# Both norms' deviations together in attention, first gate of the second feed-forward in the score banks, last block maxima scaled on VectorE

## The diff under test

Four things are edited. In attention steps 2 to 5 the deviations of both norms (attention's sequences 4 to 7, the second feed-forward's 0 to 3) are counted by one set of four GpSimd operations over 8 columns, in part 1 of the step; before, the second feed-forward's norm was counted in part 0 and attention's in part 1. ScalarE's first half of `x_normalise` goes from part 1 to part 2 of each step. The first gate of the second feed-forward is written to the score banks `b_s`, after the last scores, and its silu reads them; the pieces of its step 0 are woven otherwise into the last attention step. `SCALED` goes from 6 to 5, so the scales of sequence 5 are counted in step 1 of the second feed-forward. Of the first feed-forward's pairs, 11 to 15 have their maxima scaled by VectorE.

```diff
-    SCALED = 6
+    SCALED = 5
+    JOINT = 4
...
+            def joint(self, n):
+                return self.first_joint <= n < self.first_joint + JOINT
...
+        def h_down_by_gpsimd(n):
+            return n < 2*B-5
...
-        ffn_norm = LayerNorm("ffn_norm")
-        att_norm = LayerNorm("att_norm")
+        ffn_norm = LayerNorm("ffn_norm", 1, B)
+        att_norm = LayerNorm("att_norm", 0, 4)
...
             weights("table for feed-forward")
-            attend(B, B, (0, 1, 2))
+            weights("first gate of feed-forward")
             last(0, 0, False, (0,))
+            attend(B, B, (0,))
+            attend(B, B, (1,))
+            attend(B, B, (2,))
+            last(0, 0, False, (1,))
+            last(0, 0, False, (2,))
             attend(B, B, (3,))
-            last(0, 0, False, (1, 2, 3))
+            last(0, 0, False, (3,))
...
+        def gate_bank(n):
+            return b_s if n == PAIRS * B else b_g
...
+            def both_inv_std(q):
+                for norm in (att_norm, ffn_norm):
+                    pool.wait_ge(norm.s_mean_var, norm.first_joint + q + 1)
+                    pool.wait_ge(norm.s_rows, norm.first_joint + q)
+                g.tensor_tensor(both_var_eps[:, :, :], both_mean_var[:, :, :, 1],
+                                eps[:, :].rearrange("p (w t) -> p w t", w=2), ALU.add).then_inc(s_both_var, 1)
+                g.tensor_tensor(both_nmean[:, :, :], both_mean_var[:, :, :, 0],
+                                minus_one[:, :].rearrange("p (w t) -> p w t", w=2), ALU.mult).then_inc(s_both_var, 1)
+                pool.wait_ge(s_both_var, 2 * q + 1)
+                g.tensor_tensor(both_rstd[:, :, :], both_var_eps[:, :, :],
+                                minus_half[:, :].rearrange("p (w t) -> p w t", w=2), ALU.pow).then_inc(s_both_rstd, 1)
+                pool.wait_ge(s_both_var, 2 * q + 2)
+                pool.wait_ge(s_both_rstd, 2 * q + 1)
+                g.tensor_tensor(both_nmean_rstd[:, :, :], both_nmean[:, :, :], both_rstd[:, :, :],
+                                ALU.mult).then_inc(s_both_rstd, 1)
...
-                        if start and pair(2 * k - 1):
+                        if start and pair(2 * k - 1) and h_down_by_gpsimd(2 * g - 1):
                             h_down(2 * g - 1, 1, k == 1)
...
-                        if start and seq(k):
+                        if start and seq(k) and h_down_by_gpsimd(2 * g):
                             h_down(2 * g, 0, k == 0)
...
-                if ahead(k - 2) and 0 in parts:
+                joint = seq(k - 2) and att_norm.joint(b + 2)
+                if ahead(k - 2) and 0 in parts and not joint:
                     inv_std(ffn_norm, B + b - 2, False)
+                if joint and 1 in parts:
+                    both_inv_std(b - 2)
+                elif seq(k + 2) and 1 in parts:
+                    inv_std(att_norm, b + 2, k == -2)
...
-                if ahead(k - 3) and 3 in parts:
+                if 0 <= k - 3 < SCALED and 3 in parts:
                     pool.wait_ge(s_xsum, B + b - 3)
                     x_quotient(B + b - 3, (k - 3) % 2)
...
-                s.activation(sg[:, j, :, :], b_g[:, :, 0:F], ACT.Silu).then_inc(s_silu, 1)
+                s.activation(sg[:, j, :, :], gate_bank(n)[:, :, 0:F], ACT.Silu).then_inc(s_silu, 1)
...
-                    if i == 1 and ahead(k - 2):
+                    if i == 2 and ahead(k - 2):
                         act.wait_ge(s_xv, B + b - 3)
                         x_normalise(B + b - 2, b - 2, k % 2, (0, 1))
...
+                    if pair(2 * k - 1) and not h_down_by_gpsimd(2 * g - 1):
+                        h_down(2 * g - 1, 1, k == 1)
...
+                    if seq(k) and not h_down_by_gpsimd(2 * g):
+                        h_down(2 * g, 0, k == 0)
...
-                    if i == 1 and ahead(k - 3):
+                    if i == 1 and 0 <= k - 3 < SCALED:
                         x_largest(B + b - 3, (k - 3) % 2)
...
+                elif piece == "first gate of feed-forward":
+                    gate(PAIRS * B, 0, B, 0, "scores")
...
+                elif bank == "scores":
+                    pe.wait_ge(s_nmax, 4 * B)
...
-                    last = t_.matmul(b_g[:, t, 0:F], xqT[:, par, c * P:(c + 1) * P], wguT[:, 0, :], start=True, stop=True)
+                    last = t_.matmul(gate_bank(n)[:, t, 0:F], xqT[:, par, c * P:(c + 1) * P], wguT[:, 0, :], start=True, stop=True)
```

More of the change, by code:

```diff
@@ L64, in macaron_kernel @@
         above = sb("above", [P, T * P])
-        minus_half = sb("minus_half", [P, T])
-        minus_one = sb("minus_one", [P, T])
-        eps = sb("eps", [P, T])
+        minus_half = sb("minus_half", [P, 2 * T])
+        minus_one = sb("minus_one", [P, 2 * T])
+        eps = sb("eps", [P, 2 * T])
         round_base = sb("round_base", [P, 1])
@@ L211, in w_rows, with __init__ @@
             return WR if m < 2 else P
+        both_mean_var = sb("both_mean_var", [P, 2, T, 2])
+        both_nmean = sb("both_nmean", [P, 2, T])
+        both_var_eps = sb("both_var_eps", [P, 2, T])
+        both_rstd = sb("both_rstd", [P, 2, T])
+        both_nmean_rstd = sb("both_nmean_rstd", [P, 2, T])
+        s_both_var = sem("both_var_ready")
+        s_both_rstd = sem("both_rstd_math")
         class LayerNorm:
-            def __init__(self, name):
+            def __init__(self, name, which, first_joint):
                 self.stats = sb(f"{name}_stats", [P, T, 6])
[L218 to L222, removed]
+                self.mean_var = both_mean_var[:, which, :, :]
+                self.nmean = both_nmean[:, which, :]
+                self.var_eps = both_var_eps[:, which, :]
+                self.rstd = both_rstd[:, which, :]
+                self.nmean_rstd = both_nmean_rstd[:, which, :]
+                self.first_joint = first_joint
                 self.s_stats = sem(f"{name}_stats_done")
@@ L227, in __init__, with alone, wait_rstd @@
                 self.s_rows = sem(f"{name}_rows_ready")
+            def joint(self, n):
+                return self.first_joint <= n < self.first_joint + JOINT
+            def alone(self, n):
+                return n if n < self.first_joint else n - JOINT
+            def wait_rstd(self, eng, n):
+                if self.joint(n):
+                    eng.wait_ge(s_both_rstd, 2 * (n - self.first_joint) + 2)
+                else:
+                    eng.wait_ge(self.s_rstd, 2 * self.alone(n) + 2)
+        def h_down_by_gpsimd(n):
+            return n < 2*B-5
         def h_largest_done(n):
-            return n + 1 if n < PAIRS * B else 2 * n + 1 - PAIRS * B
+            return n + 1 if h_down_by_gpsimd(n) else 2 * n + 1 - (2*B-5)
         def wait_h_down(eng, n):
-            if n < PAIRS * B:
-                eng.wait_ge(s_hdown, n + 1)
-            else:
-                eng.wait_ge(s_hmath, 2 * n + 2 - PAIRS * B)
-        ffn_norm = LayerNorm("ffn_norm")
-        att_norm = LayerNorm("att_norm")
+            if h_down_by_gpsimd(n):
+                eng.wait_ge(s_hdown, n + 1 - 0)
+            else:
+                eng.wait_ge(s_hmath, h_largest_done(n) + 1)
+        ffn_norm = LayerNorm("ffn_norm", 1, B)
+        att_norm = LayerNorm("att_norm", 0, 4)
         block = ctx.enter_context(nc.Block())
@@ L457, in inv_std @@
                     pool.wait_ge(norm.s_rows, n)
[L458 to L461, removed]
+                g.tensor_tensor(norm.var_eps, norm.mean_var[:, :, 1], eps[:, 0:T], ALU.add).then_inc(norm.s_var, 1)
@@ L462, in inv_std @@
+                g.tensor_tensor(norm.nmean, norm.mean_var[:, :, 0], minus_one[:, 0:T], ALU.mult).then_inc(norm.s_var, 1)
+                pool.wait_ge(norm.s_var, 2 * norm.alone(n) + 1)
+                g.tensor_tensor(norm.rstd, norm.var_eps, minus_half[:, 0:T],
                                 ALU.pow).then_inc(norm.s_rstd, 1)
-                pool.wait_ge(norm.s_var, 2 * n + 2)
-                pool.wait_ge(norm.s_rstd, 2 * n + 1)
-                g.tensor_tensor(norm.nmean_rstd[:, :], norm.nmean[:, :], norm.rstd[:, :],
+                pool.wait_ge(norm.s_var, 2 * norm.alone(n) + 2)
@@ L466, in inv_std @@
+                pool.wait_ge(norm.s_rstd, 2 * norm.alone(n) + 1)
+                g.tensor_tensor(norm.nmean_rstd, norm.nmean, norm.rstd,
                                 ALU.mult).then_inc(norm.s_rstd, 1)
+            def both_inv_std(q):
[13 more added lines that the diff above has]
+                                ALU.mult).then_inc(s_both_rstd, 1)
@@ L468, in an_normalise @@
             def an_normalise(b):
-                pool.wait_ge(att_norm.s_rstd, 2 * b + 2)
-                g.tensor_tensor(an_scaled[:, :, :], tiles(b), att_norm.rstd[:, :].unsqueeze(2).to_broadcast([P, T, D]),
+                att_norm.wait_rstd(pool, b)
+                g.tensor_tensor(an_scaled[:, :, :], tiles(b), att_norm.rstd.unsqueeze(2).to_broadcast([P, T, D]),
                                 ALU.mult).then_inc(s_anscaled, 1)
@@ L473, in an_normalise @@
```

(30 more changed lines are left out.)

## The computation

```python
x = x + 0.5 * ffn(layernorm(x))
x = x + attention(layernorm(x))        # causal, one head of 128, softmax
x = x + 0.5 * ffn(layernorm(x))

def fp4_quant_dequant(x):              # blocks of 16 along the last axis
    scale = maximum(max(abs(xb)) / 6.0, 1e-12)
    idx = searchsorted(_MID, abs(xb / scale))
    return _GRID[idx] * sign(xb) * scale
def fp4_linear(x, w):
    return fp4_quant_dequant(x) @ fp4_quant_dequant(w).T
def ffn(x):                            # width 352, the weights shared by both parts
    h = silu(fp4_linear(x, w_gate)) * fp4_linear(x, w_up)
    return fp4_linear(h, w_down)
```

## Baseline

| what | before |
|---|---|
| time, median of 3 | 273.27 us (272.75 to 273.39) |
| time of the profiled execution | 273.19 us |
| its span | 271.4 us |
| TensorE matmul busy | 238.0 us, 88% |
| VectorE busy | 222.3 us, 82% |
| GpSimd busy | 208.6 us, 77% |
| ScalarE busy | 177.0 us, 65% |
| granted TensorE clock, mean | 0.987 of full |

### Its profile

The page is one execution under the profiler, slowest core; times in us unless marked ns, Lnnn a source line. Parts: engine busy times, 40 slices in busy tenths (PEclk is TensorE's granted clock), DMA queues, the critical chain, the costliest instruction groups (busy, mean ns, idle before and its releaser), DMA issues.

```text
span 271.4 us, 4966 instructions
## 1 busy us (share of the span) xinstructions
PE 238.0 (88%) x1419; PEld 183.6 (68%) x1419; DVE 222.3 (82%) x593; ACT 177.0 (65%) x382; POOL 208.6 (77%) x290
## 2 busy tenths in 40 slices
PE   0492879999999799999999999969789899899995
PEld 0471557787787677887788766845458568668685
DVE  3776999999999766627789997877999898987883
ACT  2545576786786464865679887983757758756562
POOL 4666689999999988635667899727788898896681
PEclk9999599999999999999999999999999999999999
DMA  7800000000000000000000000000000010110104
GB/s 174 243 0 1 0 2 2 0 2 1 0 2 1 0 4 0 0 4 0 0 4 1 0 2 0 5 1 0 0 0 18 24 39 10 32 39 2 39 0 117
DMA packets 7424, 5.24 MB, mean 19 GB/s; under 512 B 294, under 2 KB 6630, under 8 KB 7398
## 3 DMA queue, kind: packets, MB, share of 16 engines
q1 hardware_dynamic: 6822, 4.56, 6.1%
q10 hardware_dynamic: 576, 0.38, 0.6%
HBM read 2.83 MB, written 2.10 MB: 18 GB/s over the span
## 4 chain that ended last, share of the span: by engine, by line
PE 38%; POOL 18%; DVE 17%; issue 15%; ACT 9%; DMA 1%; DVEq 0%; POOLq 0%; ACTq 0%
PE b_d L1330 7%; POOL hq L525 6%; PE b_s L1373 5%; PE b_g L1281 4%; PE b_u L1291 4%; POOL h_v L506 3%; PE b_g L1305 3%; PE b_g L1400 3%; DVE hid L938 2%; ACT xn L649 2%; PE b_u L1387 2%; PE b_x L1438 2%; DVE h_amax L942 2%; POOL resid L533 2%; PE b_g L1242 2%
## 5 line engine op out<-in xcount | busy, mean ns | idle before, releaser
L506 POOL TENSOR_TENSOR h_v<-hid,h_inv 128x704 f32<-128x704 f32 x31 | 43.0, 1387 | 11.3 <-DVE h_inv L960 10.5
L1330 PE MATMUL b_d<-wdT,hqT 128*128 128x128 f32 x372 | 50.3, 277 | 0.5 <-ACT hqT L717 0.5
L1281 PE MATMUL b_g<-wguT,xqT 128*128 128x352 f32 x128 | 45.9, 481 | 5.4 <-ACT hqT L717 2.6
L525 POOL TENSOR_TENSOR hq<-h_ngrid,h_nscale 128x352 f32<-128x352 f32 x63 | 48.2, 786 | 2.4 <-DVE h_ngrid L989 1.9
L1330 PEld LDWEIGHTS b_d<-wdT,hqT 128*128 128x128 f32 x372 | 45.9, 191 | 2.9 <-ACT resid L722 0.7
L1291 PE MATMUL b_u<-wguT,xqT 128*128 128x352 f32 x128 | 44.0, 466 | 0.5 <-DVE hid L938 0.5
L717 ACT ACTIVATE hqT<-b_g 128x384 f32<-128x384 f32 x64 | 27.8, 485 | 10.9 <-PE b_g L1305 10.9
L938 DVE TENSOR_TENSOR hid<-sg,b_u 128x704 f32<-128x704 f32 x32 | 28.1, 877 | 6.9 <-PE b_u L1291 5.1
L693 ACT ACTIVATE sg<-b_g 128x704 f32<-128x704 f32 x32 | 24.0, 749 | 14.6 <-PE b_g L1281 14.4
L1281 PEld LDWEIGHTS b_g<-wguT,xqT 128*128 128x128 f32 x128 | 22.4, 194 | 16.3 <-ACT hqT L717 4.1
L1291 PEld LDWEIGHTS b_u<-wguT,xqT 128*128 128x128 f32 x128 | 23.4, 193 | 13.8 <-DVE hid L938 2.9
(11 more groups left out here) (125 smaller groups left out, 483.5 us busy)
## 6 DMA issues: line engine op xcount, KB each, us to landing
out<-resid SPq DMA_DIRECT2D x7, 256.0 KB, 2.3
resid<-L_attn_x SPq DMA_DIRECT2D x2, 256.0 KB, 4.8
w_gate_raw<-L_ffn_w_gate SPq DMA_DIRECT2D x1, 176.0 KB
w_up_raw<-L_ffn_w_up SPq DMA_DIRECT2D x1, 176.0 KB
w_down_raw<-L_ffn_w_down ACTq DMA_DIRECT2D x1, 176.0 KB, 5.3
out<-resid SPq DMA_DIRECT2D x1, 128.0 KB, 1.8
out<-resid SPq DMA_DIRECT2D x2, 64.0 KB, 1.6
qkv_raw<-L_attn_W_q ACTq DMA_DIRECT2D x1, 64.0 KB, 2.8
```

The source lines that it names most:

```text
L506: g.tensor_tensor(h_v4[:, j, :].rearrange("p (n k) -> p n k", k=BLOCK), hid[:, j, :, :].rearrange("p t (n k) -> p (t n) k", k=BLOCK), h_in ...
L525: g.tensor_tensor(hq[:, j, t, 0:F].rearrange("p (n k) -> p n k", k=BLOCK), h_ngrid[:, j, t * F:(t + 1) * F].rearrange("p (n k) -> p n k", ...
L1281: last = t_.matmul(b_g[:, t, 0:F], xqT[:, par, c * P:(c + 1) * P], wguT[:, 0, :], start=True, stop=True)
L1330: last = t_.matmul(at, hqT[0:r, j, t, c * P:(c + 1) * P], wdT[0:r, c, :], start=not start and not before_last and c == 0, stop=(c == FC - 1))
```

## On the chip

Faster: a run takes 1.3% less time than it did.

| what | before | after |
|---|---|---|
| time, median of 5 | 273.07 us (272.64 to 273.39) | 269.49 us (269.19 to 269.95) |
| ratio, 95% interval | | 0.9873 (0.9858 to 0.9887) |
| span of the profiled execution | 271.4 us | 267.4 us |
| GpSimd busy | 208.6 us, 77% | 203.1 us, 76% |
| VectorE busy | 222.3 us, 82% | 223.9 us, 84% |

The kernel became 3.58 us, 1.3%, faster; 269.7 us was forecast. First, the head of the page after: busy time and share of the span by engine, and the chain that ended last.

A forecast was written before the change was run, and what follows sets the result against it. Three stretches were taken to bound the kernel: GpSimd ending the first feed-forward, GpSimd's norms in attention, TensorE idle at the turn. 1.4 + 1.2 + 1.0 = 3.6 us takes 273.3 to 269.7 us; range 267.6 to 272.4 us.

The forecast's parts named there:

- VectorE scales the last five pairs' block maxima in the first feed-forward: End of the first feed-forward: maxima scaled on VectorE let each of these quotients start 0.9 us earlier; 1.4 us counted.
- only the last two or so pairs lie on the path: End of the first feed-forward: only about two quotients count, where TensorE has nothing else; basis of the 1.4 us.
- the maxima ready before GpSimd is free: End of the first feed-forward: scaled on VectorE, the maxima no longer hold up the quotient, which starts 0.9 us earlier.
- Counting both norms together: Attention steps where GpSimd leads the chain: takes at least three short operations away; 1.2 us of 1.77 counted.
- the two steps were counted as 17.21 us and 1.77 too long: Attention, 149.25 to 166.46: two steps take 17.21 us together, 1.77 more than at TensorE's 7.72 us each.
- The doubt about the power's price: Attention's joint count: no row shows whether a power over eight columns costs one or two of 0.98 us.
- over half a microsecond a step: Attention: even with the power's cost doubled, the joint count frees this much in each step.
- The turn to the second feed-forward: Between attention and the second feed-forward: gate in the score banks ends TensorE's 1.53 us idle wait; net 1.0 us.
- The gross gain of some 2 us at the first hidden product: At the turn: with the gate done earlier, the first hidden product follows attention's last sum at once.
- the two costs booked against the early gate: At the turn: about 1.1 us of one sequence's scaling moves into full step 1; attention's last transposes are delayed.
- The forecast's way to the slower side: Power doubles, later normalised rows hold up ScalarE, VectorE stretches lengthen beyond the gate's gain: 274.8 us; slower given 0.09.

## Review

### Why the prediction was right, and where it was not

The time forecast was 269.7 us and 269.49 us was measured, from 273.07. That the sum came out so close is luck, because two of its steps erred in opposite directions: 1.4 + 1.2 + 1.0 us were forecast, and by the traces it is 2.3 + 0.4 + 1.1.

**The main cause of the gain is that VectorE scales the last five pairs' block maxima in the first feed-forward.** With that part alone the kernel took 270.33 us against 273.16 (ratio 0.9901), and the trace shortens by 2.28 us in that stretch and nowhere else. The forecast had the mechanism right, a 0.36 us operation held up by what GpSimd had queued before it, but sized it at 1.4 us, on the claim that only the last two or so pairs lie on the path. What failed is that claim. The last stretch, which it meant, gave 0.76 us; there the last quotient did follow its maxima 0.84 us sooner. But the forecast had the maxima ready before GpSimd is free, and instead GpSimd was free first and waited 1.15 us for the inverse. The other 1.52 us came from one interval between two hidden products further ahead: that interval, in which a scaling sat behind a 1.53 us rescaling on GpSimd and made VectorE wait 1.53 us, went from 6.47 to 4.95 us. Both TensorE and VectorE stood still for GpSimd's order there, though all were busy on average.

**Counting both norms together was forecast at 1.2 us and gave 0.1 us in the steps that it changes.** The step that failed is the inference that, since GpSimd leads the chain there with a power for each norm, work taken off GpSimd shortens the step. With the norms counted apart again, all else changed, the kernel took 269.26 us, against 269.49 with the joint count. The first of the two deviations had been free: it was counted while GpSimd had to wait for ScalarE's rounding numbers, which came 0.08 us before the sum started. Made 0.8 us cheaper in the kernel before, it changed nothing (ratio 1.0006), while the same cut in the other deviation, which stands between that sum and the normalised rows, took 1.4 us off the trace and 0.5% off the time. The profile's chain had held both. The joint count stands on the path whole: it waits for the later of the two variances (GpSimd idle 1.00 us), and its power takes 1.64 us where one took 1.02 and the two 2.04. In the last of its steps the stretch from the deviations to the scaled rows did shrink, from 4.75 to 3.51 us, but the new wait ahead of it took 1.00 us back and a GpSimd operation behind it, slowed beside VectorE, another 0.33: the step took 9.03 us instead of 8.90. Part of the forecast's basis was also misread: the two steps were counted as 17.21 us and 1.77 too long, from an entry of the chain (149.25) to the start of an instruction (166.46); between the starts of the instructions it is 17.38 us (149.08 to 166.46), 1.96 more than twice the 7.71 us of the step before. The doubt about the power's price was stated and the answer lies between the two cases (0.62 us more for four more columns), but the gain "over half a microsecond a step" did not follow from it, since the place decided. Another 0.3 us came in the two steps after, most likely from ScalarE's normalisation moved behind an exponential; that was not run by itself, and the times do not resolve it.

**The turn to the second feed-forward was forecast at 1.0 us net and gave 1.1** (270.52 us with it undone, all else changed; 1.12 us in the trace). The gross gain of some 2 us at the first hidden product was 2.39, and 1.3 of it were lost by the end. Of the two costs booked against the early gate one came as said: attention's last transposes started 0.6 us later behind the last maximum. The other, the sequence's scaling moved into the second part, cost 0.51 us there. By the trace it was no cost in sum: with the scaling put back into attention the last sums and the first hidden product started 0.85 us later, because an operation ahead of them waited 1.07 us for ScalarE, and the last stretch of the trace was 0.78 us longer. By the times (269.71 us with it put back, 269.49 without) the move gives nothing that can be told, so how the turn's microsecond divides between the early gate and the move stays open.

The forecast's way to the slower side, a doubled power with ScalarE and VectorE held up, did not come: the power over eight columns took 1.64 us and not 2.04, and neither attention as a whole nor what follows it became longer.

The joint count's step also shows neighbours slowing each other: VectorE's `x_ngrid` started 0.07 us behind GpSimd's row scaling and took 1.51 us, where it took 0.69 alone. The Trainium skill, page "SBUF — State Buffer", section "SBUF: two separate sides", has a port pair that a GpSimd operation that reads SBUF and a VectorE operation with two SBUF inputs take in turn, whoever starts first holding it to its end. The trace agrees here: GpSimd's operation kept its 1.04 us and ended at about 160.2, the VectorE one ended 0.5 us later, and GpSimd's next operation took 1.37 us instead of 1.04. It does not agree for the power: in the kernel before `x_ngrid` started at 161.01, in the middle of GpSimd's power over four columns (160.59 to 161.61), which also reads SBUF, and took 0.69 us all the same. So joining the norms moved `x_ngrid`, in this step, from beside an operation that did not slow it to beside one that did.

### What to carry to other kernels

An engine that leads the chain of waits is not by that short of time. Before merging or moving its small operations, look at each for whether it fills a wait that stays (here 0.8 us a step off one deviation was worth 0 us and off its twin 1.4 us), and test it by making it cheap in place. A short operation in the middle of a dependency costs what the in-order queue ahead of it costs, so 0.2 us on the engine that holds the data can beat 0.36 us on one with a 1.5 us operation queued, even if the first is the busier. And when a gain at one point is partly lost later, undo the supposed costs one by one, since an operation can cost more in the place that it left, and compare the times with the traces: here they did not divide the gain alike.

### What the runs showed of the hardware

- GpSimd's power over 128x4 took 1.02 us and over 128x8 1.64 us, while sums and products of either size took 0.20 us. The price hangs on the columns but is far from doubled, so merging two saves 0.4 us of power time and three short operations.
- In the profiled execution of the kernel after, the granted clock fell after 187.10, behind 1.52 us in which TensorE did no matmul; four gate matmuls took 2.66 us there. Windows of the kernel after and of the one with the norms apart (columns: stretch, its length, busy us and instructions of each engine, granted clock, DMA share, GB/s):

```profile
187.10:192.00 4.90, 4.86 (x15) 3.14 (x16) 4.83 (x8) 3.24 (x6) 4.20 (x5) 0.65 0.00 0
```

```profile
187.00:192.00 5.00, 4.07 (x17) 2.31 (x18) 4.93 (x8) 3.42 (x7) 4.22 (x5) 1.00 0.00 0
```

At 0.65 of full speed on average the engine spent part of the stretch at the lower of its two levels, 1.2 GHz instead of 2.4; in the other kernel it kept full speed behind the same idle time (1.52 us), and its four gate matmuls took 1.45 us. The distance from the third hidden product to the fourth was 4.95 us in both (188.10 to 193.05; 187.89 to 192.84), so the slow spell cost nothing in that interval.
